# Three batches sorted for the second experts inside the block softmax program, and the first stage's row statistics by batch norm instructions

## The chip, the cores and the metric

The kernel runs on one core of one Trainium2 chip. The metric is the device time of the whole program in microseconds, as the median of several runs. Before the change it is 2717.22 us (three runs, 2714.66 to 2718.54).

Five engines of the core work side by side, each through its own list of instructions: TensorE (PE in the profile; PEld is its weight load), VectorE (DVE), ScalarE (ACT), GpSimd (POOL) and SyncE (SP), which issues most of the DMAs. They meet only at semaphores. Work memory is SBUF, 128 partitions wide, and the matmul results go to the eight banks of PSUM.

## What is computed

The input x has 4 batches of 1024 tokens with 128 features, in float32. Four residual steps follow each other:

```python
x = x + attn_a(layernorm(x))      # one head, sigmoid instead of softmax, q and k normalized by row
x = x + ffn(layernorm(x))         # 8 experts, top 2 by a router
x = x + attn_b(layernorm(x))      # 16 heads of 64, softmax by blocks of 64 keys, see below
x = x + ffn(layernorm(x))         # the same experts and weights again
```

`attn_b` goes over the 16 blocks of keys and divides the running output by the running sum at every block, so each block of keys gets a weight of its own:

```python
m_new = jnp.maximum(m, s.max(axis=-1))
p = jnp.exp(s - m_new[..., None])
alpha = jnp.exp(m - m_new)
l_new = alpha * l + p.sum(axis=-1)
o_new = (alpha[..., None] * o + jnp.einsum('bhnqk,bhkd->bhnqd', p, vj)) / l_new[..., None]
```

The part that the change moves is the head of `ffn`, which is cut here to what decides which expert a token goes to:

```python
xf = _layernorm(x.reshape(-1, Dd), ln_g, ln_b)     # of rows that were normalized once already
logits = xf @ router_w
scores, idx = jax.lax.top_k(logits, K)             # K = 2 of 8
gate = jax.nn.softmax(scores, axis=-1)
```

and each expert begins with a second row norm of xf.

## The kernel before

The program runs stage after stage; X, all 4096 tokens as 32 tiles of 128, stays in SBUF throughout. A batch is 8 tiles (`TPB`).

1. **Sigmoid attention** (`sigmoid_attention`, 0 to 218 us). For each batch 16 equal steps, each one block of keys against half of the queries: scores on TensorE, sigmoid on ScalarE (L321), product with v on TensorE (L276). VectorE makes the next batch ready beside them: it adds the bias to q, k and v (L339), then normalizes q and k and the next batch's tokens with the class `Norm` (L69 to L122). `Norm` sums the rows (L91), takes the mean off (L93), has ScalarE square everything, sums the squares (L104), has ScalarE take the root, and multiplies (L121). Ahead of batch 0 none of this has anything beside it. TensorE turns the weight matrices first (L256) and VectorE copies them (L373); the turned q and k (L232) come last before the first scores. `Fold` prepares the expert weights in the same stage on GpSimd and VectorE.
2. **Sort for the experts** (`sort_tokens`). Batch after batch: statistics of the rows by batch norm instructions (L559, L562), root and inverse (L571 to L575), gain and shift, statistics of the result, its second norm (L753), TensorE's transposes and 8-column matmuls for the logits (L688), the two best of 8 on VectorE, TensorE's triangular matmul for the counts, and the place of each token in its expert's list (L775 to L784). GpSimd then scatters the rows to the DRAM array `f_sorted` with 16 indirect DMAs a batch (L672). After the last batch the block table is made, and `run_experts` loads sorted rows in 39 blocks of 256 (L884).
3. **Experts**, then the **block softmax stage** (`block_softmax_attention`, its slots from 648 to 2283 us), then sort and experts once more (second sort 2325.8 to 2443.7 us), then combining and storing.

The block softmax stage has 32 head pairs, 8 for each batch of tokens, and each pair is worked in 4 slots of 4 query tiles, 128 slots in all, with 4 more to drain. Each engine runs its own list of slots (`slots`), and the slots differ between the engines by what stands between the operations. A slot has four quarters k = 0 to 3. In quarter k TensorE computes the scores of one query tile (L1440), turns a tile of weighted probabilities of the slot three earlier (`LAG = 3`, L1453), and multiplies turned tiles with v (L1420, in quarter 0 for the slot before that). In quarter 1 it makes the output projection (L1465), whose result VectorE adds to X (L1604). VectorE takes block maxima of each score tile (L1581) and the row maximum (L1589), ScalarE the exponential (L1535), VectorE the block sums (L1568). In quarter 0 of the next slot VectorE runs two scans over the 16 blocks (L1591, L1597) and the reciprocal (L1598), in quarter 1 a third scan (L1611), and then GpSimd multiplies the four tiles by the block weights (L1649). ScalarE copies turned tiles (L1523), the attention output (L1517), and computes the fall of the maxima (L1539).

The q, k and v of the next head pair are made in the same slots. TensorE projects into one shared PSUM bank, `misc` (L1397), ScalarE splits the result into a high and a low part, GpSimd finishes the low part (L1643), and SP deals both out to the tiles of the next pair (L1350), 8 DMAs for k. The output projection uses the same bank, one user after the other, by `misc_free`. SP's list of a pair also holds the load of the next tokens and two or three pieces of the zeros that clear `f_sorted` for the second sort: `clear.sync(sp, i, PAIRS - 1)`, 43 pieces over 31 pairs.

GpSimd's list of a slot is, in this order, the low parts of the slot before and the four weighings:

```python
for k in range(GT):
    made = projected((sl - 1) // 8, (sl - 1) % 8, k, sl <= groups)
    if made and made[0] == "qk":
        low(made[1], made[3])
for k in range(GT):
    if (scores or r == 0) and not (isinstance(sl, int) and sl == 0):
        weigh(sl - 1, (r - 1) % 8, k)
```

## Time and profile before

| | before |
|---|---|
| median of 3 runs | 2717.22 us (2714.66 to 2718.54) |
| the profiled execution | 2720.8 us, its span 2719.0 us |
| TensorE busy | 2362.2 us, 87% |
| VectorE busy | 2261.3 us, 83% |
| ScalarE busy | 1610.7 us, 59% |
| GpSimd busy | 1470.1 us, 54% |
| mean granted clock of TensorE | 0.927 |

The span is the time from the first to the last instruction of the profiled execution. Busy shares are an average over stages of very different kind, so the page alone does not tell what bounds any one of them. Its slices do, in part; each digit is the busy share in tenths of one fortieth of the span, and PEclk is the granted TensorE clock in tenths:

```profile
PE   5993199955999999999999999999999999419994
DVE  5537577767999999999999999999999998757775
POOL 0003634423666666667667666766666666363442
PEclk8995599976999999999999999999999999659997
```

The long run of nines in the middle is the block softmax stage. The ones at the fifth and the thirty-sixth digit lie in the two sorts; the first three digits are the sigmoid stage.

### The profile page before, as it was taken

To read this page: it belongs to the slowest core of one execution; us is meant where nothing else is said; L and a number is where in the kernel's file an instruction comes from. 1 tells how busy PE (TensorE), PEld (TensorE's weight loads), DVE (VectorE), ACT (ScalarE), POOL (GpSimd) and SP (SyncE) were. 2 spreads that over 40 slices of the span, in tenths; PEclk is the share of its full clock that TensorE was granted. 3 is DMA by queue.
4 is the path that set the end of the run, shared out by engine and by line. 5 is a ranking of instruction groups with operands and counts; after the bars stand their busy time and mean duration, and the time that the engine had idled before them with its cause. 6 is when DMAs were issued, how large, how long until landed. Compare 5 with 4: busy or idle time off the path is not lost. (4 is left out here: it accounts for less than half of the span.)

```text
span 2719.0 us, 43633 instructions
## 1 busy us (share of the span) xinstructions
PE 2362.2 (87%) x15040; PEld 1805.1 (66%) x15040; DVE 2261.3 (83%) x4472; ACT 1610.7 (59%) x2749; POOL 1470.1 (54%) x1041
## 2 busy tenths in 40 slices
PE   5993199955999999999999999999999999419994
PEld 2543178843777777777777777777777777318883
DVE  5537577767999999999999999999999998757775
ACT  2541033324777777777777777777777776103333
POOL 0003634423666666667667666766666666363442
PEclk8995599976999999999999999999999999659997
DMA  3441156654323423423423433433342340015664
GB/s 97 151 153 70 50 182 185 194 138 122 93 71 88 107 64 86 110 70 79 115 66 85 96 85 78 94 88 74 89 104 64 90 102 1 22 51 184 194 186 156
DMA packets 158314, 281.04 MB, mean 103 GB/s; under 512 B 31340, under 2 KB 100850, under 8 KB 158096
## 3 DMA queue, kind: packets, MB, share of 16 engines
q1 hardware_dynamic: 148432, 259.30, 36.2%
q0 software_dynamic: 9664, 18.97, 2.0%
q8 instruction: 120, 1.97, 0.3%
q14 instruction: 98, 0.80, 0.1%
HBM read 118.14 MB, written 63.31 MB: 67 GB/s over the span
## 5 line engine op out<-in xcount | busy, mean ns | idle before, releaser
L1649 POOL TENSOR_TENSOR b_prob<-b_prob,b_weight 128x1024 f32<-128x1024 f32 x512 | 958.3, 1904 | 542.5 <-DVE b_weight L1611 542.5
L1581 DVE TENSOR_REDUCE b_bmax<-b_score 128x16 f32<-128x1024 f32 x512 | 621.6, 1214 | 67.5 <-PE b_score L1440 49.9
L1535 ACT ACTIVATE b_prob<-b_score,b_neg_m 128x1024 f32<-128x1024 f32 x512 | 580.3, 1133 | 54.9 <-DVE b_neg_m L1589 54.9
L1523 ACT ACTIVATE b_pT<-b_turn 128x512 f32<-128x512 f32 x1024 | 559.8, 608 | 86.2 <-PE b_turn L1453 77.3
L1568 DVE TENSOR_REDUCE b_bsum<-b_prob 128x16 f32<-128x1024 f32 x512 | 605.6, 1202 | 0.0
L1453 PE MATMUL b_turn<-ident,b_prob 128*128 128x128 f32 x4096 | 531.3, 273 | 3.3 <-ACT b_pT L1523 3.3
L1453 PEld LDWEIGHTS b_turn<-ident,b_prob 128*128 128x128 f32 x4096 | 479.7, 141 | 74.1 <-ACT b_pT L1523 3.3
L1440 PE MATMUL b_score<-b_KH,b_QS 128*128 128x512 f32 x1024 | 479.8, 469 | 15.2 <-ACT b_prob L1535 11.8
L1420 PE MATMUL b_acc<-b_pT,b_V 128*64 128x256 f32 x4096 | 470.3, 382 | 0.0
L1440 PE MATMUL b_score<-b_KL,b_QS 128*128 128x512 f32 x1024 | 404.7, 395 | 0.0
L1420 PEld LDWEIGHTS b_acc<-b_pT,b_V 128*64 128x64 f32 x4096 | 282.0, 137 | 151.3 <-issue 21.2
L980 ACT ACTIVATE f_e_act<-f_e_x,f_e_w 128x256 f32<-128x256 f32 x312 | 158.6, 508 | 283.9 <-DVE f_e_x L1033 283.9
L1033 DVE TENSOR_SCALAR f_e_x<-f_e_p,f_e_w 128x256 f32<-128x256 f32 x312 | 167.2, 536 | 158.6 <-PE f_e_p L928 158.5
L1440 PEld LDWEIGHTS b_score<-b_KH,b_QS 128*128 128x128 f32 x1024 | 194.2, 190 | 138.2 <-issue 94.3
L1440 PEld LDWEIGHTS b_score<-b_KL,b_QS 128*128 128x128 f32 x1024 | 195.1, 190 | 42.1 <-issue 14.6
L928 PE MATMUL f_e_p<-f_e_zT,f_e_w 128*128 128x256 f32 x624 | 197.7, 399 | 16.5 <-DMA f_e_w<-f_weights 9.6
L1001 POOL TENSOR_SCALAR f_e_hT<-f_e_hid 128x512 f32<-128x512 f32 x78 | 47.4, 608 | 267.5 <-DVE f_e_hid L1041 267.5
L929 PE MATMUL f_e_p<-f_e_zT,f_e_w 128*128 128x256 f32 x624 | 188.2, 384 | 0.0
L993 POOL DMA_INDIRECT f_outputs<-f_e_y,f_e_dest x156 | 156.1, 1000 | 38.7 <-issue 36.9
L672 POOL DMA_INDIRECT f_sorted<-f_s_zall,f_s_slots x128 | 126.2, 986 | 88.3 <-DVE f_s_slots L784 51.7
L1539 ACT ACTIVATE b_fall<-b_run_max 128x64 f32<-128x64 f32 x128 | 32.9, 257 | 224.9 <-DVE b_run_max L1595 224.9
L939 PEld LDWEIGHTS f_e_py<-f_e_w,f_e_hT 128*128 128x128 f32 x1248 | 150.7, 192 | 8.0 <-issue 3.4
(205 smaller groups left out, 2952.5 us busy)
## 6 DMA issues: line engine op xcount, KB each, us to landing
f_e_w<-f_weights SPq DMA_DIRECT2D x78, 776.0 KB, 4.5
f_sorted<-zeros SPq DMA_DIRECT2D x86, 387.0 KB, 5.7
b_KH<-b_k_high SPq DMA_DIRECT2D x128, 256.0 KB, 4.8
b_KL<-b_k_low SPq DMA_DIRECT2D x128, 256.0 KB, 5.2
b_QS<-b_q_high SPq DMA_DIRECT2D x64, 256.0 KB, 3.8
b_QS<-b_q_low SPq DMA_DIRECT2D x64, 256.0 KB, 4.8
b_hb<-b_hT SPq DMA_DIRECT2D x31, 512.0 KB, 5.2
f_e_z<-f_sorted SPq DMA_DIRECT2D x78, 129.0 KB, 2.2
```

Source lines behind the costliest of these rows:

```text
L928: pe.matmul(p2[deep][:, 0:ROWS], up_w(i, 1, c), zT[i][:], start=True, stop=True).then_inc(x2_done, 1)
L929: pe.matmul(p1[deep][:, 0:ROWS], up_w(i, 0, c), zT[i][:], start=True, stop=True).then_inc(up_done, 1)
L980: act.activation(act2[c % 2][:], x2[c % 2][:], ACT.Silu, bias=bias(i, 1, c)).then_inc(act_ready, 1)
L1033: dve.tensor_scalar(x2[c % 2][:], p2[(HC * i + c) % DEEP][:, 0:ROWS], bias(i, 2, c), bias(i, 3, c), ALU.max, ALU.min).then_inc(x2_ready, 1)
L1420: last = pe.matmul(acc[h * HD:(h + 1) * HD, 0:QT * P], V[par][:, kt, h * HD:(h + 1) * HD], pT(g, kp)[h][:, kk * QT * P:(kk + 1) * QT * P], ...
L1440: last = pe.matmul(score[k % 2][:, c * HALF:(c + 1) * HALF], QS[par][h][:, q * P:(q + 1) * P], Kx[par][h][:, c * HALF:(c + 1) * HALF], sta ...
L1453: last = pe.transpose(turn[h][:, (kk * QT + q) * P:(kk * QT + q + 1) * P], prob[gr % 4][h * QT + q][:, (2 * k + kk) * P:(2 * k + kk + 1) * P],
L1523: act.activation(pT(g, k)[h][:], turn[h][:], ACT.Copy).then_inc(evac, 1)
L1535: act.activation(prob[r % 4][k][:], score[k % 2][:], ACT.Exp, bias=neg_m[r % 2][:, k:k + 1]).then_inc(prob_ready, 1)
L1568: dve.tensor_reduce(bsum[r % 2][:, k, :], prob[r % 4][k][:].rearrange("p (n c) -> p n c", c=KV_BLOCK), AX, ALU.add).then_inc(sum_ready, 1)
L1581: maxima = chain.mark(dve.tensor_reduce(bmax[r % 2][:, k, :], score[k % 2][:].rearrange("p (n c) -> p n c", c=KV_BLOCK), AX, ALU.max))
L1649: pool.tensor_tensor(tile, tile, weight[r % 2][:, k, :].unsqueeze(2).to_broadcast([P, NB, KV_BLOCK]), ALU.mult).then_inc(scaled, 1)
```

## The change

The batch that the softmax stage has finished with is sorted for the second experts while the next batch's heads are being worked. A new class `LateSort` puts one batch's sort into 31 slots. It starts at slot 37 for batch 0 and 32 slots later for each of the next two (`FIRST, EVERY = 37, 32`), and t counts the slots from there. The batches' X is complete by then. The second `sort_tokens` keeps the fourth batch alone (`FIRST = BATCH - 1`, `LEFT = 1`) and the block table. In the slots of one batch stand:

| t | VectorE, end of quarter 0 | other engines |
|---|---|---|
| 0, 1 | 4 row statistics each | |
| 2, 3 | 8 aggregates; variance | |
| 4 | | ScalarE at the slot's end: logarithm and exponential of 8 columns (the inverse root), a table load ahead of each |
| 5 | Newton step and bias, 5 operations | |
| 6, 7 | | ScalarE at the slot's end: 4 row scalings each |
| 8, 9 | | GpSimd at the slot's start: gain; shift |
| 10 to 15 | the same for the second norm | TensorE in quarters 2, 3 of 13: 4 transposes, 4 passes for the logits; ScalarE copies the turned rows (t = 13) and takes logarithm and exponential (t = 14) |
| 14, 18 | copy of 4 tiles' logits out of `misc` | TensorE in 17 as in 13 |
| 19 to 21 | the two best of 8, 12 operations | TensorE in quarter 2 of 21: two matmuls for the counts |
| 22 to 24 | counts, scan, places | ScalarE at the end of 22, 23: 4 row scalings each |
| 25 to 30 | | GpSimd at the slot's start: 3, 3, 2, 3, 3, 2 scatters, and twice the row numbers |

Three more things change. `f_sorted` is cleared in 86 pieces of half the size, within the first 12 pairs of the softmax stage, because the scatters now begin in slot 62; the same smaller pieces clear the array for the first sort. Both runs of the experts share one set of semaphores. In the first stage `Norm` is gone: `RowNorm`, which the sorts use, does both norms with batch norm instructions, q's and k's statistics one tile behind the bias add, and ScalarE no longer squares.

The diff, cut to its core:

```diff
-SQUARE_AT, ROOT_AT, FOLD_AT = 8, 11, 13
+ROOT_AT, FOLD_AT = 10, 13
...
+        x_norm, qk_norm = RowNorm(sb, "x_norm"), RowNorm(sb, "qk_norm", 2 * TPB)
+        var_ready, std_ready = sem("var_ready"), sem("std_ready")
...
+                def qk_stats(b, j):
+
+                    dve.wait_ge(qkv_taken, TPB * b + j + 1)
+                    for a in range(2):
+                        last = dve.bn_stats(qk_norm.parts[:, 2 * j + a, :], qkv[b % 2][:, j, a, :])
+                    return last
...
+                        if j:
+                            qk_stats(b, j - 1)
+                    qk_norm.from_parts(dve, chain, qk_stats(b, TPB - 1), 1.0, EPS).then_inc(var_ready, 1)
...
                 add_bias(0)
-                norms(0)
+                qk_rows(0)
+                x_variance(1)
...
-    DEEP = 6
+    DEEP = 3
...
+    FIRST = BATCH - 1 if late else 0
+    LEFT = BATCH - FIRST
...
+class LateSort:
...
+    FIRST, EVERY = 37, 32
...
+    def when(self, sl):
+
+        n, t = divmod(sl - self.FIRST, self.EVERY)
+        return (n, t) if 0 <= n < BATCH - 1 else (0, -1)
...
+        if t == 8:
+            if n == 0:
+                pool.wait_ge(self.loaded, 48)
+            pool.wait_ge(self.normal, n + 1)
+            pool.tensor_tensor(data, data, self.gain[:].unsqueeze(1).to_broadcast(wide), ALU.mult).then_inc(self.scaled, 1)
+        if t == 9:
+            pool.wait_ge(self.scaled, n + 1)
+            pool.tensor_tensor(data, data, self.shift[:].unsqueeze(1).to_broadcast(wide), ALU.add).then_inc(self.xf_ready, 1)
...
+        if 25 <= t < 31:
+            k, third = divmod(t - 25, 3)
+            for i in range(3 * third, min(3 * third + 3, TPB)):
+                pool.indirect_dma_start(out=self.sorted_rows, out_offset=bass.IndirectOffsetOnAxis(ap=self.slots[:, k, i:i + 1], axis=0),
+                                        in_=self.rows[:, i, :], in_offset=None).then_inc(self.moved, 16)
...
+        if t in (13, 17) and k == 2:
+            misc_free()
+            if half == 0:
+                pe.wait_ge(self.xf_ready, n + 1)
+            for i in range(4):
+                last = pe.transpose(self.misc[:, i * P:(i + 1) * P], self.rows[:, 4 * half + i, 0:D], self.ident[:])
+            last.then_inc(self.turned, 1)
+            last_use[0] = (self.xfT_ready, 2 * n + half + 1)
+        if t in (13, 17) and k == 3:
+            misc_free()
+            if n == 0 and half == 0:
+                pe.wait_ge(self.loaded, 48)
+            for i in range(4):
+                last = pe.matmul(self.misc[:, i * self.E8:(i + 1) * self.E8], self.xfT[:, i * P:(i + 1) * P], self.rw[:],
+                                 start=True, stop=True)
+            last.then_inc(self.routed, 1)
+            last_use[0] = (self.logits_taken, 2 * n + half + 1)
+        if t == 21 and k == 2:
+            misc_free()
+            pe.wait_ge(self.picked_ready, n + 1)
...
+            pe.matmul(self.misc[:, 0:NE], self.before[:], flat, start=True, stop=True)
+            pe.matmul(self.misc[:, NE:2 * NE], self.ones[:], flat, start=True, stop=True).then_inc(self.counted, 1)
+            last_use[0] = (self.counts_taken, n + 1)
...
+        if t in (4, 14):
+            m = 2 * n + (1 if t == 14 else 0)
+            act.wait_ge(self.measured, m + 1)
+            act.activation(self.fix[:], self.var[:], ACT.Ln).then_inc(self.inverse, 1)
+            act.wait_ge(self.inverse, 2 * m + 1)
+            act.activation(self.rstd[:], self.fix[:], ACT.Exp, scale=-0.5).then_inc(self.inverse, 1)
+        if t in (6, 7):
...
+            for i in range(4 * (t - 6), 4 * (t - 6) + 4):
+                last = act.activation(self.rows[:, i, 0:D], self.X[:, n * TPB + i, :], ACT.Identity,
+                                      scale=self.rstd[:, i:i + 1], bias=self.bias[:, i:i + 1])
...
+        if t in (22, 23):
...
+        if t in (0, 1):
+            if t == 0:
+                dve.wait_ge(wo_taken, 32 * (n + 1))
+            self.statistics(dve, chain, lambda i: self.X[:, n * TPB + i, :], t)
+        if t == 2:
+            self.aggregate(dve, chain)
+        if t == 3:
+            self.variance(dve, chain, 1.0 + EPS, EPS * EPS)
+        if t == 5:
+            self.correct(dve, chain, 2 * n)
...
+        if t in (10, 11):
...
+        if t in (14, 18):
+            half = (t - 14) // 4
+            dve.wait_ge(self.routed, 2 * n + half + 1)
+            dve.tensor_copy(self.logits[:, 4 * half:4 * half + 4, :],
+                            self.misc[:, 0:4 * E8].rearrange("p (j e) -> p j e", e=E8)).then_inc(self.logits_taken, 1)
+        if t == 19:
...
+            link(dve.tensor_reduce(self.top[:, 0, T], self.logits[:], AX, ALU.max))
+            link(dve.tensor_tensor(self.equal[:], self.logits[:], wide(self.top[:, 0, T]), ALU.is_equal))
+            link(dve.tensor_tensor(self.equal[:], self.equal[:], rev, ALU.mult))
+            link(dve.tensor_reduce(self.first_of[:], self.equal[:], AX, ALU.max))
+        if t == 20:
+            link(dve.tensor_tensor(self.picked[:, 0], self.equal[:], wide(self.first_of[:]), ALU.is_equal))
...
+        if t == 21:
...
+        if t == 22:
+            NE = TPB * E8
+            dve.wait_ge(self.counted, n + 1)
+            dve.tensor_copy(self.within[:], self.misc[:, 0:NE].rearrange("p (n e) -> p n e", e=E8))
...
+        if t == 23:
+            dve.wait_ge(self.counts_taken, n + 1)
+            link(dve.tensor_tensor_scan(flat(self.prefix), flat(self.first_zero), flat(self.per_tile), 0.0, ALU.mult, ALU.add))
...
+        if t == 24:
+            link(dve.tensor_tensor(self.within[:], self.within[:], self.per_tile[:].rearrange("p e n -> p n e"), ALU.add))
...
+                dve.wait_ge(self.moved, 32 * TPB * n)
+            dve.tensor_copy(self.slots[:], self.slot_f[:]).then_inc(self.slots_ready, 1)
...
+CLEAR_IN = 12
+PLACE_AT = 0
...
-                    clear.sync(sp, i, PAIRS - 1)
+                    if i < CLEAR_IN:
+                        clear.sync(sp, i, CLEAR_IN)
...
+                        late.tensor(pe, sl, k, misc_free, last_use)
...
+                        if k == 2:
+                            late.scalar_turned(act, sl)
...
+                    late.scalar(act, sl)
...
+                        if k == PLACE_AT:
+                            late.vector(dve, chain, sl, wo_taken)
...
+                    late.pool(pool, sl)
```

The order of VectorE in the softmax stage, at the end of the first quarter of slot 56 (t = 19) and the beginning of the second. `b_score` is the score tile, `b_run_max` and `b_run_sum` the running block values, `b_misc` the shared bank. Before:

```order
L1591 SCALAR_TENSOR_TENSOR b_run_max<-b_first_low,b_bmax 128x64
L1568 TENSOR_REDUCE b_bsum<-b_prob 128x16 x2
L1595 TENSOR_TENSOR b_run_max<-b_run_max,b_neg_m 128x64
L1597 SCALAR_TENSOR_TENSOR b_run_sum<-b_first_least,b_bsum 128x64
L1598 RECIPROCAL b_inv_l<-b_run_sum 128x64
L1581 TENSOR_REDUCE b_bmax<-b_score 128x16
L1586 TENSOR_TENSOR b_inv_l<-b_inv_l,b_fall 128x64
L1589 TENSOR_REDUCE b_neg_m<-b_bmax 128x1
```

and now, where `l_top` and the `b_l_` names are the late sort's own:

```order
L1857 SCALAR_TENSOR_TENSOR b_run_max<-b_first_low,b_bmax 128x64
L1834 TENSOR_REDUCE b_bsum<-b_prob 128x16 x2
L1861 TENSOR_TENSOR b_run_max<-b_run_max,b_neg_m 128x64
L1863 SCALAR_TENSOR_TENSOR b_run_sum<-b_first_least,b_bsum 128x64
L1864 RECIPROCAL b_inv_l<-b_run_sum 128x64
L1041 TENSOR_REDUCE l_top<-b_l_logits 128x8
L1042 TENSOR_TENSOR b_l_equal<-b_l_logits,l_top 128x64
L1043 TENSOR_TENSOR b_l_equal<-b_l_equal,b_l_rev 128x64
L1044 TENSOR_REDUCE b_l_first_of<-b_l_equal 128x8
L1847 TENSOR_REDUCE b_bmax<-b_score 128x16
L1852 TENSOR_TENSOR b_inv_l<-b_inv_l,b_fall 128x64
L1855 TENSOR_REDUCE b_neg_m<-b_bmax 128x1
```

Four operations of the sort stand between the reciprocal and the maxima of the second score tile.

ScalarE, from the last exponential of slot 41 (t = 4) to the output copy of slot 42. `b_turn` is the bank of turned probabilities, `b_oT` the attention output. Before:

```order
L1535 ACTIVATE b_prob<-b_score,b_neg_m 128x1024
L1523 ACTIVATE b_pT<-b_turn 128x512 x2
L1535 ACTIVATE b_prob<-b_score,b_neg_m 128x1024
L1539 ACTIVATE b_fall<-b_run_max 128x64
L1517 ACTIVATE b_oT<-b_acc 128x256
```

and now:

```order
L1800 ACTIVATE b_prob<-b_score,b_neg_m 128x1024
L951 ACT_TABLE_LOAD
L951 ACTIVATE b_l_fix<-b_l_var 128x8
L953 ACT_TABLE_LOAD
L953 ACTIVATE b_l_rstd<-b_l_fix 128x8
L1786 ACTIVATE b_pT<-b_turn 128x512 x2
L1800 ACTIVATE b_prob<-b_score,b_neg_m 128x1024
L1804 ACTIVATE b_fall<-b_run_max 128x64
L1780 ACTIVATE b_oT<-b_acc 128x256
```

Two table loads and two operations on 8 columns stand between the two slots.

GpSimd in slots 61 to 65 of the softmax stage (the last of t = 24 to t = 28 for batch 0). `b_k_low` is the low part that SP deals out. Before:

```order
L1649 TENSOR_TENSOR b_prob<-b_prob,b_weight 128x1024 x4
L1643 TENSOR_TENSOR b_k_low<-b_k_low,b_k_high 128x512 x2
L1649 TENSOR_TENSOR b_prob<-b_prob,b_weight 128x1024 x12
L1643 TENSOR_TENSOR b_q_low<-b_q_low,b_q_high 128x512 x2
```

and now, with the scatters as `DMA`:

```order
L1917 TENSOR_TENSOR b_prob<-b_prob,b_weight 128x1024 x4
L891 IOTA b_l_rows 128x8
L897 DMA f_sorted<-b_l_rows,b_l_slots 33024x129 x3
L1911 TENSOR_TENSOR b_k_low<-b_k_low,b_k_high 128x512 x2
L1917 TENSOR_TENSOR b_prob<-b_prob,b_weight 128x1024 x4
L897 DMA f_sorted<-b_l_rows,b_l_slots 33024x129 x3
L1917 TENSOR_TENSOR b_prob<-b_prob,b_weight 128x1024 x4
L897 DMA f_sorted<-b_l_rows,b_l_slots 33024x129 x2
L1917 TENSOR_TENSOR b_prob<-b_prob,b_weight 128x1024 x4
L891 IOTA b_l_rows 128x8
L897 DMA f_sorted<-b_l_rows,b_l_slots 33024x129 x3
L1911 TENSOR_TENSOR b_q_low<-b_q_low,b_q_high 128x512 x2
```

The first three scatters stand ahead of the low parts of k, the others ahead of a slot's weighings.

## Rows read from the trace of the kernel before

**Rows 1.** Busy by stretch: length, PE, PEld, DVE, ACT, POOL, clock, DMA share, GB/s.

```profile
46.10:218.40 172.30, 164.41 (x568) 89.14 (x568) 75.69 (x127) 73.60 (x108) 11.39 (x7) 0.96 0.39 139
647.60:2283.10 1635.50, 1614.40 (x11182) 1230.31 (x11183) 1554.64 (x2402) 1260.95 (x2060) 1094.04 (x627) 1.00 0.36 85
2325.80:2443.70 117.90, 26.61 (x112) 23.94 (x112) 83.58 (x368) 13.17 (x23) 64.85 (x74) 0.51 0.12 37
```

**Rows 2.** Timeline, second sort: start, length, engine, line, operation, [wait before it].

```profile
2325.89 1.64 DVE L559 BATCH_NORM_STATS2 f_s_xn_parts<-X 128x6 f32<-128x128 f32 x8 [0.32 <-PEq L1321]
...
2350.25 0.20 DVE L571 RECIPROCAL f_s_xn_rstd<-f_s_xn_std 128x8 f32<-128x8 f32 x1
...
2393.17 0.19 DVE L571 RECIPROCAL f_s_xn_rstd<-f_s_xn_std 128x8 f32<-128x8 f32 x1
...
2413.01 0.17 DVE L784 CAST f_s_slots<-f_s_slot_f 128x16 uint32<-128x16 f32 x1
...
2433.89 0.96 POOL L672 DMA_INDIRECT f_sorted<-f_s_zall,f_s_slots  x1 [0.31 <-issue]
...
2443.73 0.40 SPq L884 DMA_DIRECT2D f_e_z<-f_sorted  x1
```

**Rows 3.** Timeline, first block maximum of slots 64, 66, 67 and 68.

```profile
1469.31 1.23 DVE L1581 TENSOR_REDUCE b_bmax<-b_score 128x16 f32<-128x1024 f32 x1
...
1495.65 1.23 DVE L1581 TENSOR_REDUCE b_bmax<-b_score 128x16 f32<-128x1024 f32 x1
...
1508.43 1.21 DVE L1581 TENSOR_REDUCE b_bmax<-b_score 128x16 f32<-128x1024 f32 x1
...
1521.04 1.23 DVE L1581 TENSOR_REDUCE b_bmax<-b_score 128x16 f32<-128x1024 f32 x1
```

**Rows 4.** VectorE groups, 1500 to 2000 us: busy us, mean ns, idle before.

```profile
L1581 DVE TENSOR_REDUCE b_bmax<-b_score 128x16 f32<-128x1024 f32 x156 | 189.5, 1215 | 19.2 <-PE b_score L1440 13.6
...
L1591 DVE TENSOR_TENSOR_SCAN b_run_max<-b_first_low,b_bmax 128x64 f32<-128x64 f32 x38 | 37.5, 988 | 0.0
...
L1597 DVE TENSOR_TENSOR_SCAN b_run_sum<-b_first_least,b_bsum 128x64 f32<-128x64 f32 x39 | 10.9, 279 | 0.0
```

**Rows 5.** Groups of VectorE instructions in the second sort.

```profile
L559 DVE BATCH_NORM_STATS2 f_s_zn_parts<-f_s_xf 128x6 f32<-128x128 f32 x32 | 6.6, 279 | 0.1
L562 DVE BATCH_NORM_AGGREGATE f_s_zn_both<-f_s_zn_parts 128x2 f32<-128x6 f32 x32 | 2.6, 153 | 0.1
...
L753 DVE TENSOR_SCALAR f_s_zall<-f_s_xf,f_s_zn_both,f_s_zn_rstd 128x128 f32<-128x128 f32 x32 | 8.9, 366 | 0.1
...
L780 DVE TENSOR_TENSOR f_s_per_tile<-f_s_per_tile,f_s_place 128x64 f32<-128x64 f32 x4 | 0.9, 224 | 0.1
```

**Rows 6.** Timeline of GpSimd in a slot of the softmax stage.

```profile
1497.57 2.51 POOL L1643 TENSOR_TENSOR b_k_low<-b_k_low,b_k_high 128x512 fp32r<-128x512 f32 x2
...
1503.30 7.49 POOL L1649 TENSOR_TENSOR b_prob<-b_prob,b_weight 128x1024 f32<-128x1024 f32 x4 [3.22 <-DVE b_weight L1611]
```

**Rows 7.** TensorE: eight transposes, softmax stage; the logits' group, second sort.

```profile
1503.30 1.03 PE L1453 MATMUL b_turn<-ident,b_prob 128*128 128x128 f32 x8
...
L688 PE MATMUL f_s_route<-f_s_rw,f_s_xfT 128*128 128x8 f32 x64 | 14.3, 362 | 2.7 <-ACT f_s_xfT L707 2.7
```

**Rows 8.** ScalarE: table load, its follower, two slot starts, row scalings.

```profile
76.23 1.28 ACT L321 ACT_TABLE_LOAD   x1
78.27 1.13 PE L276 MATMUL a_acc<-a_AT,a_qkv 128*128 128x512 f32 x2 [0.97 <-ACT a_AT L321]
...
1487.03 0.26 ACT L1539 ACTIVATE b_fall<-b_run_max 128x64 f32<-128x64 f32 x1 [1.11 <-DVE b_run_max L1595]
...
1513.33 0.26 ACT L1539 ACTIVATE b_fall<-b_run_max 128x64 f32<-128x64 f32 x1 [2.33 <-DVE b_run_max L1595]
...
L1181 ACT ACTIVATE b_prob<-b_prob,gates 128x128 f32<-128x128 f32 x32 | 9.8, 392 | 23.8 <-DMA b_prob<-f_outputs 23.8
```

**Rows 9.** SP's last deal of K; its page row; a stretch's DMA load.

```profile
1507.14 1.23 SPq L1350 DMA_DIRECT2D b_KL<-b_k_low  x1
...
b_KL<-b_k_low SPq DMA_DIRECT2D x128, 256.0 KB, 5.2
...
1503.00:1506.00 3.00, 3.00 (x22) 2.54 (x21) 2.68 (x6) 2.90 (x5) 2.70 (x2) 1.00 1.00 201
```

**Rows 10.** Timeline of the first stage up to the turned q and k.

```profile
5.33 1.22 DVE L91 TENSOR_REDUCE a_ln_sums<-X 128x8 f32<-128x1024 f32 x1 [4.39 <-DMA X<-in_L_attn_a_x]
10.70 1.09 PE L256 MATMUL a_ring<-ident,a_wnat 128*128 128x128 f32 x4 [10.70 <-DMA a_ls<-in_L_attn_a_layerscale]
...
13.03 0.68 DVE L373 COPY a_wT<-a_ring 128x512 f32<-128x512 f32 x1
...
23.79 1.25 DVE L339 TENSOR_TENSOR a_qkv<-a_ring,a_bqkv 128x384 f32<-128x384 f32 x2 [0.32 <-PE a_ring L222]
...
31.70 2.88 DVE L93 TENSOR_TENSOR a_hn<-X,a_ln_mean 128x1024 f32<-128x1024 f32 x1
...
41.68 3.77 PE L232 MATMUL a_ring<-ident,a_qkv 128*128 128x128 f32 x16 [17.24 <-DVE a_qkv L121]
```

## What I predict, and how it is worked out

> **What bounds the kernel now.** I read the views in this order. First the table of busy time by stretch, to see which stages there are and what fills them [rows 1]: in the block softmax stage TensorE is busy 1614 of 1635 us at full clock and VectorE 1555, so two engines are nearly full. In the second sort TensorE is busy 27 of 118 us at half the clock and VectorE 84, with GpSimd second. Then the timeline of that sort [rows 2]. VectorE begins batch 0 at 2325.89; its later batches start at 2350.25 and 2393.17, two periods of 21.5 us apart, and the places of the last batch are out at 2413.18. GpSimd scatters 16 columns for each batch and finishes at 2434.85; the experts' first load is issued at 2443.73. So each batch of the sort is worth one VectorE period, and the scatter of the last one and about 9 us of landing and stage change stand behind it whatever the number of batches.
>
> Next I asked which of the two full engines sets the pace of the softmax stage. The first maximum of slots 64, 66, 67 and 68 starts at 1469.31, 1495.65, 1508.43 and 1521.04 [rows 3]: two slots of 13.17 us, one of 12.78 and one of 12.61, 51.7 for a head pair. In 500 us VectorE's maxima waited 19.2 us, 13.6 of them for TensorE's scores [rows 4]. At 39 slots this is 0.5 and 0.35 us a slot. The 12.61 us slot has no such wait, so that is what a slot costs VectorE alone; four of them are 50.4, and a pair has 51.7 - 50.4 = 1.3 us free on VectorE. TensorE has less. The stage is a tie: what is added to either engine shows, less 0.3 us a slot.
>
> **The change, part by part.**
>
> *Second sort, three batches fewer.* It removes three VectorE periods, 3 x 21.4 = 64.2 us [rows 2]. The batch that stays also drops the statistics of a following batch, 1.64 + 0.64 + 0.17 us [rows 2, 5], some 2.4, and pays 0.3 for a root that had been hidden. GpSimd's 16 scatters cost 1.27 us each (0.96 busy and 0.31 between), 20 us, and start as soon as the places are out: they ended 21.7 us after 2413.18 before, and had a backlog of 0.3. Sum: -66 us. The bounds are -62 (the scatter starts late, as its first one did) and -67.
>
> *VectorE inside the softmax slots.* For each of three batches the work stands behind the reciprocal at the end of a slot's first quarter, in slots 0 to 24 after slot 37 + 32n. Prices [rows 5]: 16 statistics at 6.6/32 = 0.21 us, 16 aggregates at 2.6/32 = 0.08, some ten linked operations on 8 columns that follow each other by 0.20, and some twenty on 32 to 128 columns at 0.22 to 0.33. By slot this is 0.9, 0.9, 0.7, 0.1, 0, 1.0; then 0.9, 0.9, 0.7, 0.1, 0.2, 1.0 in slots 10 to 15; 0.2 in 18; and 1.0, 1.0, 0.9, 0.4, 0.9, 1.0 in 19 to 24. That is 3.6 + 4.0 + 5.2 = 12.8 us a batch. Behind each piece waits the second quarter's maximum, behind it ScalarE's exponential, and behind that the scores of the fourth quarter. The free 0.3 us a slot and about 0.7 us that TensorE is ahead absorb part: I take 1.3 in the first cluster, 1.3 in the second, 2.5 in the third, 5 us a batch. At no cover it is 12.8, at full cover 1.
>
> *TensorE inside the slots.* Eight transposes at 1.03/8 = 0.13, 16 passes of an 8-column matmul at 14.3/64 = 0.22 at half the clock and so about 0.11 [rows 7], and four passes for the counts: 3.1 us a batch in three slots. TensorE has nothing free there, so it shows in full, except that it lets VectorE catch up. Twice a batch the output projection must also wait until VectorE has copied the logits out of the shared bank, and once for the counts: 0.4 to 0.7 us each, 1.5.
>
> *ScalarE.* The logarithm and the exponential are in different tables: 12 table loads at 1.28 [rows 8] stand at six slot ends, 3.1 us each time with the two small operations. ScalarE waits 1.11 us there after a slot with high and low copies, 2.33 after one without [rows 8]. What is late next is the copy of the attention output and then the projection: I take 1.8 us a batch, between 0 and 4. The 16 row scalings a batch cost 9.8/32 = 0.31 us each, 1.2 us a slot, and go into that idle time.
>
> Here is the first place where the Trainium skill speaks against the change. The rows show a load of 1283 ns with the next sigmoid at its end, 77.52, and TensorE waiting 0.97 us for it [rows 8]; no further gap is seen. The skill (ScalarE: Activation LUTs, What ACT_TABLE_LOAD costs) gives the same 1283 ns and adds a drain of about 1380 ns to every switch. By it six pairs would hold ScalarE 16.6 us longer in all, and the sum below would be some 13 us worse; it is a rival below, with the price taken from the rows.
>
> *GpSimd and what is queued behind it.* Two row passes at 1.9 us and 16 scatters at 1.27 in six slots per batch. GpSimd has 7.49 us of weighing and up to 2.5 of low parts in a slot, and idles 3.2 us before the weighing [rows 6]. The worst slots get 4.1 us more and run 1 to 2 us over; the weighed tiles are read two slots later, so this is covered. But those passes and scatters stand ahead of the low parts of K, behind which SP deals K to the next pair. The last of eight deals was issued at 1507.14 and such a deal lands in 5.2 us [rows 9], about 1512.5; the next pair's scores start near 1519.8, 1.2 us ahead of its first maximum at 1521.04 [rows 3]. That is 7 us of room against 4 to 5 us of delay. I take 0 for it.
>
> A second place for the skill: two scans of one shape, both with two inputs in SBUF, take 988 ns on line 1591 and 279 ns on line 1597 [rows 4]; the long one runs while GpSimd weighs. The skill (SBUF: State Buffer, Who interferes with whom) says that a VectorE instruction with two SBUF inputs contends with a GpSimd one that reads SBUF, and that the loser blocks. The trace agrees.
>
> By those two rows, 0.7 us each time: where GpSimd runs later than before, in slots 8, 9, 25, 26, 28 and 29 of a batch, its operations now lie beside the short scans and the two-input products at the end of the first quarter. One or two are hit in each of the six, 0 to 9 us a batch; I take four hits, 2.8 us.
>
> Softmax stage in all, for a batch: 5 + 3.1 + 1.5 + 1.8 + 2.8 = 14.2. The waits overlap: while TensorE waits for one engine the others catch up, and I count 80%: 11.3 a batch, +34 us. Lower bound 14 (TensorE's own 9.4 and 1.5 a batch), upper 65: VectorE's 38.4 and TensorE's 9.4 uncovered, and ScalarE's six pairs at 3.1 all shown, 66.
>
> *Clearing in 12 pairs, in 86 half pieces.* The bytes are the same. Each pair gets 7 or 8 pieces, 1.4 MB, ahead of the next load of tokens: at 201 GB/s [rows 9] that is 7 us, against 2 to 4 before, and the load is needed two quarters into the next pair, some 10 us after its start. Covered: 0.
>
> *First stage.* The row squares leave ScalarE, but the steps of 1.7 us ran on beside them; only the two table loads cost TensorE anything (0.97 us shown, [rows 8]), and they stay. So the gain is at the start. The copy of the turned weights waited for the first norm until 13.03; TensorE's transposes are done at 11.79 [rows 10], and eight statistics, eight aggregates, the root and eight scalings (1.64 + 0.64 + 0.17 + 0.4 + 1.0 + 2.2 = 6.1 from 5.33) end at 11.4: 1.2 us gained. Then, from the end of the last bias add at 25.04 to the transposes at 41.68, 16.6 us pass. What stays is the last statistics 0.45, 16 aggregates 1.3, the variance, root and inverse 1.7 and 16 scalings at 8.9/32 = 0.28, 4.4: 7.9. The interleaved statistics add 1.2, and GpSimd's fold stands beside the scalings: it stretched one pass from 1.22 to 2.88 us before [rows 10], so 1.5 to 4 for it. That makes 10.6 to 13, and a gain of 5.4; less 0.6, since the next batch's rows now come just behind it. Sum: -6, between -8 and -4.
>
> **The sum.** -66 + 34 - 6 = -38 us. The profiled execution took 2720.8 us (span 2719.0), 3.6 over the median of 2717.2; the difference carried over gives 2717.2 - 38 = 2679 us.
>
> **The rivals.** *VectorE hides it.* The free 1.3 us of a pair and the room at the second quarter would take nearly all; TensorE's 9.4 us, 4.5 for the bank and 2 for the rest show. For it: VectorE's maxima wait for scores in three of four slots [rows 3, 4]. Against it: up to 5.2 us in six slots in a row, with 2 us free. Softmax +16: 2661 us.
>
> *It runs in series.* Each piece on VectorE, the copies out of the shared bank and the table pairs show in full. For it: the 12.61 us slot without a wait, and TensorE at 99%. Against it: three slots of a pair have a wait to give. Softmax +62: 2707 us.
>
> *Table switches cost twice what their rows show.* If what follows the load is also held back 1.3 us, a pair costs 5.7 instead of 3.1: +12 on the forecast, 2691 us. The first stage's sigmoids speak against it [rows 8].
>
> *The clock falls (slower than before).* TensorE stands at 1.2 GHz in both sorts, where it is busy 23% [rows 1], and at 2.4 in the softmax stage. If the new gaps in the loaded slots bring it down there, a slot's 12 us of TensorE work become 24. Six slots per batch at the low level would be 3 x 6 x 12 = 216 us less the overlap; break-even is at three slots in all above the forecast (38/12). Half of them, less the overlap, give 2679 + 100 = 2780. Against it: with 1 us lost of 13 TensorE stays over 90% busy, and the first stage kept 0.96 of the clock at 95% [rows 1].
>
> *The move does not shorten the sort*, because the one batch left waits for something that the other three hid (the load of gain and shift, the root). It is at most 2 us by the first batch's own timeline [rows 2], so it is in the range and no case of its own.
>
> **Chances.** Forecast, 2667 to 2692: 0.50. VectorE hides it: 0.20. In series: 0.16. Tables: 0.09. Clock: 0.05, of which 0.03 end above 2722. Likeliest time 2679, range 2656 to 2701: the forecast's own bounds widened by the two next cases, leaving out half of the serial one. A measurement of this kernel tells 0.2%, 5.4 us, from no change. Faster by more than that: 0.94; within it: 0.02; slower: 0.04.
>
> **What would show it.** The sort after the softmax stage is 118 - 66 = 52 us from first statistics to first expert load, with 16 scatters. The four-slot period stays 51.7 in pairs 1 to 8 and grows in pairs 9 to 15, 17 to 23, 25 to 31, most around slots 56 to 61; TensorE's idle time names ScalarE's exponentials there. The first scores of stage one start at 40 instead of 46.1. If a pair before slot 37 is longer, the clearing is not covered; if the first scores of a pair wait for K's deals, GpSimd's queue is not. A granted clock under 1.0 in slots 56 to 61 would prove the slow rival. The forecast is wrong if the softmax stage grows by less than 20 or more than 50 us.

## The result, and the profile after it

The changed kernel takes **2684.46 us** (median of 6 runs, 2684.13 to 2687.65) against 2716.86 us before (median of 6, 2714.66 to 2720.18); two more executions of the changed kernel on record took 2684.42, the profiled one, and 2690.82 us. The ratio is 0.9882, with a 95% interval of 0.9870 to 0.9895: 32.4 us faster. The forecast was 2679 us, with a range of 2656 to 2701.

The first view is the page of the changed kernel, its busy times and three of its groups (columns: busy us, mean ns | idle time before it and what ended that):

```profile
span 2682.6 us, 44016 instructions
PE 2357.0 (88%) x15040; PEld 1792.3 (67%) x15040; DVE 2262.8 (84%) x4665; ACT 1621.8 (60%) x2803; POOL 1482.4 (55%) x1060
...
L1847 DVE TENSOR_REDUCE b_bmax<-b_score 128x16 f32<-128x1024 f32 x512 | 620.3, 1211 | 37.6 <-PE b_score L1702 23.7
L1800 ACT ACTIVATE b_prob<-b_score,b_neg_m 128x1024 f32<-128x1024 f32 x512 | 582.4, 1137 | 95.2 <-DVE b_neg_m L1855 94.8
...
L1702 PE MATMUL b_score<-b_KH,b_QS 128*128 128x512 f32 x1024 | 473.7, 463 | 26.3 <-ACT b_prob L1800 25.1
```

Over the page of before, VectorE is idle less before its maxima (37.6 us instead of 67.5, of which TensorE's scores ended 23.7 instead of 49.9), and ScalarE's exponentials wait more for VectorE (95.2 instead of 54.9). By these waits VectorE sets the pace more often than before. The stretches that answer to [rows 1]:

```profile
40.99:216.10 175.11, 162.15 (x568) 89.08 (x568) 74.25 (x307) 67.07 (x103) 11.36 (x6) 0.96 0.48 136
642.00:2316.40 1674.40, 1633.56 (x11267) 1237.57 (x11267) 1619.79 (x2605) 1292.29 (x2138) 1143.23 (x681) 1.00 0.35 84
2359.20:2407.80 48.60, 6.60 (x28) 5.98 (x28) 24.98 (x109) 5.35 (x8) 17.07 (x26) 0.53 0.08 25
```

| | forecast | measured in the two traces |
|---|---|---|
| second sort, first statistics to the first expert load | -66 | 117.8 -> 48.6 us: -69.3 |
| softmax stage, first maximum of slot 0 to that of slot 127 | +34 | 1635.5 -> 1674.3 us: +38.9 |
| everything ahead of slot 0 (first stage, first sort, first experts) | -6 | 647.6 -> 642.1 us: -5.5 |
| everything else | 0 | -0.5 |
| sum | -38 | -36.4 |

So the sum of the two traces is met within 2 us. The other 4 us between 36.4 and 32.4 belong to the traces of before: the first execution lay 3.6 us over its median. A second profiled execution of it is below. The 5.5 us ahead of slot 0 hide a miss: the first stage is 2.2 us shorter and the first sort 0.1, and the other 3.2 stand in the first experts' stage, for which the forecast had nothing.

That the sum is right does not mean that its terms are. The length of a slot repeats to 0.02 us in the unloaded slots [rows 3], so one can subtract. The table gives, for one full batch (the second), how much longer than 13.17, 13.17, 12.78 or 12.61 us its slots were, worked out from the starts of their first maxima, in the changed kernel and in the experiments that follow. The last column is the growth of the whole stage over before. The row of scan_late has to be read with care: its edit makes the fourth slot of every pair shorter by 0.36 us, loaded or not, and a batch has eight of them.

| us | t 0-7 | t 8, 9 | t 10-13 | t 14-18 | t 19-24 | t 25-31 | batch | stage |
|---|---|---|---|---|---|---|---|---|
| after | 1.5 | 2.6 | 1.3 | 1.3 | 2.6 | 5.1 | 14.5 | 38.9 |
| scatter_between | 1.5 | 2.6 | 1.3 | 1.3 | 2.6 | 4.1 | 13.5 | 37.5 |
| rows_moved | 1.6 | 0.0 | 1.0 | 1.3 | 2.6 | 5.1 | 11.6 | 30.0 |
| both_moved | 1.6 | 0.0 | 1.0 | 1.3 | 2.6 | 0.2 | 6.8 | 20.3 |
| scan_late | 0.8 | 0.0 | 0.6 | 1.1 | 1.3 | -0.7 | 3.1 | 5.4 |
| tensor_twice | 1.5 | 2.6 | 2.7 | 2.7 | 2.6 | 5.1 | 17.2 | 46.8 |
| no_tables | 1.2 | 2.6 | 1.3 | 1.3 | 2.6 | 5.1 | 14.2 | 38.7 |

More than half of a batch's 14.5 us, 7.7, stands in the slots in which only GpSimd has something of the sort to do (t = 8, 9 and 25 to 31). The first two batches cost 14.7 and 14.5 us, the third 9.1: most of its scatters fall into the four slots that drain the pipeline.

What happens there is seen in slot 62 (t = 25), 14.73 us long instead of 12.78. First VectorE's timeline, then GpSimd's:

```profile
1452.97 1.16 DVE L1847 TENSOR_REDUCE b_bmax<-b_score 128x16 f32<-128x1024 f32 x1
1454.05 2.34 DVE L1852 TENSOR_TENSOR b_inv_l<-b_inv_l,b_fall 128x64 f32<-128x64 f32 x1
...
1456.92 1.19 DVE L1847 TENSOR_REDUCE b_bmax<-b_score 128x16 f32<-128x1024 f32 x1
...
1450.14 1.08 POOL L897 DMA_INDIRECT f_sorted<-b_l_rows,b_l_slots  x1 [0.29 <-POOL b_l_rows L891]
1451.52 0.97 POOL L897 DMA_INDIRECT f_sorted<-b_l_rows,b_l_slots  x1 [0.30 <-issue]
1452.80 0.96 POOL L897 DMA_INDIRECT f_sorted<-b_l_rows,b_l_slots  x1 [0.30 <-issue]
1453.78 2.52 POOL L1911 TENSOR_TENSOR b_k_low<-b_k_low,b_k_high 128x512 fp32r<-128x512 f32 x2
```

The product of L1852 has 64 columns and takes 0.21 us as a rule. Here it starts 0.27 us after GpSimd's two low parts, which the three scatters have pushed back by 4 us, and ends at 1456.39, 0.1 us after them. That is 2.1 us more than it takes as a rule, and the row maximum (L1855), the exponential and the next scores stand behind it. Slot 45 (t = 8) shows it for the row pass. VectorE's two operations first, then GpSimd's pass and low parts:

```profile
1223.27 1.12 DVE L1861 TENSOR_TENSOR b_run_max<-b_run_max,b_neg_m 128x64 f32<-128x64 f32 x1
1224.32 1.38 DVE L1863 TENSOR_TENSOR_SCAN b_run_sum<-b_first_least,b_bsum 128x64 f32<-128x64 f32 x1
...
1222.12 2.19 POOL L878 TENSOR_TENSOR b_l_rows<-b_l_rows,b_l_gain 128x1024 f32<-128x1024 f32 x1 [1.16 <-ACT b_l_rows L960]
1224.27 2.53 POOL L1911 TENSOR_TENSOR b_q_low<-b_q_low,b_q_high 128x512 fp32r<-128x512 f32 x2
```

The subtraction (L1861) ends 0.1 us after the pass, though the first low part follows the pass at once; the scan behind it ends 0.15 us after that first low part. So here each operation waited for one GpSimd instruction, 0.9 and 1.1 us, and in slot 62 one operation waited for two. What decides between the two is not shown.

The same shows in the shortest, median and longest of four two-input operations of the stage, first of before, then of after:

```profile
L1591 DVE TENSOR_TENSOR_SCAN b_run_max<-b_first_low,b_bmax x128: 279/1091/1556, 657.7 to 2295.8; 128x64 f32<-128x64 f32 x128
L1586 DVE TENSOR_TENSOR b_inv_l<-b_inv_l,b_fall x128: 207/215/225, 662.2 to 2300.0; 128x64 f32<-128x64 f32 x128
L1595 DVE TENSOR_TENSOR b_run_max<-b_run_max,b_neg_m x128: 207/211/260, 660.2 to 2298.9; 128x64 f32<-128x64 f32 x128
L1597 DVE TENSOR_TENSOR_SCAN b_run_sum<-b_first_least,b_bsum x128: 276/278/282, 660.3 to 2299.1; 128x64 f32<-128x64 f32 x128
```

```profile
L1857 DVE TENSOR_TENSOR_SCAN b_run_max<-b_first_low,b_bmax x128: 278/1226/1564, 652.2 to 2329.1; 128x64 f32<-128x64 f32 x128
L1852 DVE TENSOR_TENSOR b_inv_l<-b_inv_l,b_fall x128: 206/215/2343, 656.6 to 2333.4; 128x64 f32<-128x64 f32 x128
L1861 DVE TENSOR_TENSOR b_run_max<-b_run_max,b_neg_m x128: 205/211/1164, 654.6 to 2332.3; 128x64 f32<-128x64 f32 x128
L1863 DVE TENSOR_TENSOR_SCAN b_run_sum<-b_first_least,b_bsum x128: 274/278/1382, 654.8 to 2332.4; 128x64 f32<-128x64 f32 x128
```

Summed over the stage, the scan of the running maximum (L1857) is 24.3 us longer than before, L1852 10.9, L1863 6.5 and L1861 5.1: 46.8 us of waiting inside instructions. The sort's own work on VectorE is only 39.7 us.

### The profile page after: what moved, and what is told of

Its sections match the earlier page's. It is cut to its first block and busy times, and to the rows that moved or that the text cites. A ratio compares the mean times of both kernels' runs of the same rounds, so it can differ in the third digit from the quotient of the medians.

```text
span 2682.6 us, 44016 instructions
## 1 busy us (share of the span) xinstructions
PE 2357.0 (88%) x15040; PEld 1792.3 (67%) x15040; DVE 2262.8 (84%) x4665; ACT 1621.8 (60%) x2803; POOL 1482.4 (55%) x1060
## 5 line engine op out<-in xcount | busy, mean ns | idle before, releaser
L1847 DVE TENSOR_REDUCE b_bmax<-b_score 128x16 f32<-128x1024 f32 x512 | 620.3, 1211 | 37.6 <-PE b_score L1702 23.7
L1800 ACT ACTIVATE b_prob<-b_score,b_neg_m 128x1024 f32<-128x1024 f32 x512 | 582.4, 1137 | 95.2 <-DVE b_neg_m L1855 94.8
L1702 PE MATMUL b_score<-b_KH,b_QS 128*128 128x512 f32 x1024 | 473.7, 463 | 26.3 <-ACT b_prob L1800 25.1
L1250 POOL DMA_INDIRECT f_outputs<-f_e_y,f_e_dest x156 | 156.1, 1000 | 38.7 <-issue 36.9
L1196 PE MATMUL f_e_py<-f_e_w,f_e_hT 128*128 128x128 f32 x1248 | 152.1, 275 | 3.1 <-DVE f_e_y L1278 3.1
```

Source lines behind the costliest of these rows:

```text
L1196: last = pe.matmul(py[:, q * D:(q + 1) * D], hT[i][:, c, q * P:(q + 1) * P], down_w(i, c), start=c == 0, stop=c == HC - 1)
L1702: last = pe.matmul(score[k % 2][:, c * HALF:(c + 1) * HALF], QS[par][h][:, q * P:(q + 1) * P], Kx[par][h][:, c * HALF:(c + 1) * HALF], sta ...
L1800: act.activation(prob[r % 4][k][:], score[k % 2][:], ACT.Exp, bias=neg_m[r % 2][:, k:k + 1]).then_inc(prob_ready, 1)
L1847: maxima = chain.mark(dve.tensor_reduce(bmax[r % 2][:, k, :], score[k % 2][:].rearrange("p (n c) -> p n c", c=KV_BLOCK), AX, ALU.max))
```

## The experiments

My theory (theory 1): VectorE's operations with two inputs in SBUF are held while GpSimd works through tensors in SBUF, and the late sort moved GpSimd's work beside them. The rivals are that GpSimd has too much to do in these slots and weighs late (theory 2), and that the stage simply pays for added work wherever it stands (theory 3).

**The kernel before once more**, nothing changed.

> The kernel before once more, for a second profiled execution of it. The traces of before and after differ by 36.4 us and the medians by 32.4. If the 4 us between are chance of the one profiled execution, this one ends near the median (span 2714 to 2717), and one stage in it is shorter by about 4 us than in the first profile. If profiling itself costs the 4 us, its span is 2719 again and the same in every stage.

Its span was 2717.4 us, 1.6 less than the first, which is neither of the two expectations in full. The stages differ by up to 2 us from the first trace and not in one direction: the last experts and the end took 273.4 us instead of 275.3, the first stage 0.8 us more. The softmax stage was 1635.47 us against 1635.48. So what lies ahead of slot 0 or behind the second sort is known to 2 us from one trace, and the softmax stage to 0.1.

**The late sort switched off**, all else as changed.

```diff
-        n, t = divmod(sl - self.FIRST, self.EVERY)
-        return (n, t) if 0 <= n < BATCH - 1 else (0, -1)
+        return 0, -1
...
-        gated_experts(nc, X, ident, w, folded, choices, shared, sems, 1, late)
+        gated_experts(nc, X, ident, w, folded, choices, shared, sems, 1)
```

> The changed kernel with the late sort switched off: no batch is sorted in the softmax slots and the second sort does all four; the new first stage and the clearing in 12 pairs stay. My sum: the first stage is worth 5.5 us and the clearing 0, so 2716.9 - 5.5 = 2711 us (2709 to 2713), a head pair is 51.7 us everywhere, and the late sort by itself is worth 2711 - 2684.5 = 27 us. Rival, the denser clearing costs time in the first 12 pairs: 2713 to 2717 and pairs over 51.7 us there.

Measured: 2713.7 us, ratio 0.9989 (0.9980 to 0.9999), 3.9 us under before, at the edge of what can be told. Its trace has a span of 2710.8 us, slot 0 at 640.5 instead of 647.6, and slots of 13.17, 13.17, 12.78 and 12.61 us throughout, the first 12 pairs among them. The clearing in 12 pairs is free, and the late sort by itself is worth 2713.7 - 2684.5 = 29 us.

**Scatters behind the low parts.**

```diff
+    def pool_scatter(self, pool, sl):
...
                                 low(made[1], made[3])
+                    late.pool_scatter(pool, sl)
                     for k in range(GT):
```

> The changed kernel with the scatters of a slot issued behind the low parts instead of ahead of them, still ahead of the weighings. Theory 1, VectorE's operations with two SBUF inputs are held up by the low parts that the scatters push beside them: the product with the fall of the maxima, up to 2.34 us long now, goes back under 0.3 in slots 62, 65 and 66, these slots shrink from 14.73, 14.01 and 14.40 us to about 13.0, 13.3 and 12.8, and the kernel gains 8 to 10 us: 2675. Theory 2, GpSimd has too much to do in these slots and its weighing comes late for TensorE: the same work is in the slot, the weighing starts even later, and the time is 2684 to 2688. Theory 3, it is VectorE's own added work: no change, 2684.

Measured: 2682.75 us, stage -1.4 us. The 2675 of theory 1 is missed, and neither theory alone has what happened. Slots 62 and 65 went to 12.79 and 13.19 us, as theory 1 says. But slots 63 and 66 grew, to 14.09 and 16.12. In slots 62 and 65 the row numbers and three scatters need 4.0 us between low parts and weighing, the weighings end later (the condition of theory 2), and the next slot's scan meets them. This is slot 66:

```profile
1501.51 3.98 DVE L1860 TENSOR_TENSOR_SCAN b_run_max<-b_first_low,b_bmax 128x64 f32<-128x64 f32 x1
...
1495.37 7.48 POOL L1920 TENSOR_TENSOR b_prob<-b_prob,b_weight 128x1024 f32<-128x1024 f32 x4
1502.82 2.52 POOL L1914 TENSOR_TENSOR b_k_low<-b_k_low,b_k_high 128x512 fp32r<-128x512 f32 x2
1505.50 1.01 POOL L900 DMA_INDIRECT f_sorted<-b_l_rows,b_l_slots  x1 [0.16 <-issue]
```

A scan of 0.28 us took 3.98. It began during the fourth weighing and ended 0.15 us after the second low part. It did not get its turn between the three GpSimd instructions, only when GpSimd had a gap. TensorE was not waiting for weighed tiles: none of its waits in the stage names GpSimd. So the late weighing costs through the same conflict, and theory 2 falls as a cause of its own.

**The two row passes in slots without low parts.**

```diff
-        if t == 8:
+        if t == 7:
...
-        if t == 9:
+        if t == 10:
...
-        if t in (6, 7):
+        if t in (5, 6):
...
-        if t in (10, 11):
+        if t in (11, 12):
```

> The changed kernel with GpSimd's two passes over the rows (gain, shift) moved from t = 8 and 9, where low parts stand behind them, to t = 7 and 10, where none do; ScalarE's first row scalings one slot earlier, the second statistics one later. The work on every engine stays the same. Theory 1 (contention at the second SBUF input): slots 45 and 46 shrink from 13.98 and 14.63 us to about 13.2 and 12.8, and 7 to 8 us are gained in all: 2677. Theory 3 (added work in a full stage): a slot pays wherever the work stands, 2684.

Measured: 2676.26 us; ratio to before 0.9845 (0.9829 to 0.9862). Slots 45 and 46 are 13.19 and 12.78 us, the unloaded lengths within 0.02 us, and the stage is 8.9 us shorter with the same instructions. Theory 3 falls for GpSimd's work.

**Both, with at most two scatters in a slot with low parts.**

```diff
+        shares = {25: (0, 0, 2), 26: (0, 2, 5), 27: (0, 5, 8)}
+        if n < BATCH - 2:
+            shares.update({28: (1, 0, 2), 29: (1, 2, 4), 30: (1, 4, 6), 31: (1, 6, 8)})
+        else:
+            shares.update({28: (1, 0, 3), 29: (1, 3, 6), 30: (1, 6, 8)})
```

> The changed kernel with GpSimd's two row passes in slots without low parts (t = 7 and 10) and the scatters behind the low parts, two at most in a slot with low parts, three in one without, so that no weighing is late (for the first k 2, 3, 3 in t = 25 to 27, for the second 2, 2, 2, 2 in t = 28 to 31). The scatters behind the low parts with three in every slot gained only 1.4 us: slots 62 and 65 were cured, but their late weighings held the scan of the next slots for 1.5 and 3.2 us. Theory 1 (VectorE's two-input operations are held while GpSimd works without a gap): t = 25 to 31 cost under 1.5 us a batch instead of 5.2, t = 8 and 9 nothing instead of 2.6, so 38.9 - 8.9 - 8 = 22 us for the softmax stage and 2667 us. Rival (too much work for GpSimd in these slots wherever it stands): t = 25 to 31 stay at 4 to 5 us, 2676.

Measured: 2666.61 us (ratio 0.9819, 0.9806 to 0.9832), stage +20.3 instead of +38.9. The scatters cost 0.2 us a batch instead of 5.1.

**The scan behind the block sums**, on top of that.

```diff
-                            m_i = chain.mark(dve.tensor_tensor_scan(flat(run_max), flat(first_low), flat(bmax[nr % 2]), 0.0, ALU.add, ALU.max))
                             block_sums(n, nr, GT - 2)
                             block_sums(n, nr, GT - 1)
+                            m_i = chain.mark(dve.tensor_tensor_scan(flat(run_max), flat(first_low), flat(bmax[nr % 2]), 0.0, ALU.add, ALU.max))
```

> The kernel of both_moved, and in every slot VectorE's scan of the running maximum stands behind the two block sums instead of ahead of them. Ahead of them it lies beside GpSimd's last weighing and takes 0.75 to 1.23 us instead of 0.28. Behind them it should take 0.28 in the slots without low parts and 0.75 to 1 in those with. If VectorE sets the pace, a pair loses 0.3 to 1.0 us and a loaded slot 0.5: 2640 to 2655. If TensorE's 99% set it, nothing is gained in the unloaded pairs and a few us in the loaded ones: 2660 to 2666.

Measured: **2649.01 us** (2647.28 to 2651.83), ratio to before 0.9754 (0.9741 to 0.9767). It beats both kernels of this case: 67 us under the one, 35 under the other. The scan's group between 650 and 2280 us, first in both_moved, then here:

```profile
L1864 DVE TENSOR_TENSOR_SCAN b_run_max<-b_first_low,b_bmax 128x64 f32<-128x64 f32 x125 | 141.3, 1130 | 0.0
```

```profile
L1866 DVE TENSOR_TENSOR_SCAN b_run_max<-b_first_low,b_bmax 128x64 f32<-128x64 f32 x126 | 77.0, 611 | 0.0
L1868 DVE TENSOR_TENSOR b_run_max<-b_run_max,b_neg_m 128x64 f32<-128x64 f32 x126 | 38.4, 305 | 4.3
```

VectorE saves 64 us in the scan and gives 10 back in the subtraction behind it. The softmax stage is 14.9 us shorter than in both_moved; the other 2.7 us between the medians lie outside it, where single traces differ by as much.

**The same edit in the kernel before.**

> The kernel before with nothing changed but VectorE's scan of the running maximum behind the two block sums. In the kernel with the late sort it gained 17.6 us: 0.39 us in every unloaded pair and the rest in the loaded slots. If the unloaded gain is a property of the softmax stage, each of the 32 pairs loses 0.39 us here: 2717 - 12.5 = 2704. If it only takes back what the late sort had cost, the time stays at 2717.

Measured: 2704.49 us, ratio 0.9951 (0.9934 to 0.9968). The softmax stage is 13.3 us shorter, 0.36 in the fourth slot of each pair (12.25 instead of 12.61) and a little elsewhere. So 13.3 of the 14.9 us that scan_late took from the stage are to be had without the late sort, and only 1.6 are specific to the loaded slots. Against this kernel, which has the moved scan too, the stage of scan_late is 18.7 us longer, 1640.9 us against 1622.1. That is what the late sort still costs there, not the 5.4 of the table.

**TensorE's part twice.**

```diff
-            for i in range(4):
+            for i in (0, 1, 2, 3, 0, 1, 2, 3):
...
-            for i in range(4):
+            for i in (0, 1, 2, 3, 0, 1, 2, 3):
```

> The changed kernel with TensorE's share of the late sort doubled: every transpose of the rows and every pass for the logits is done twice (same output). The forecast took TensorE's 3.1 us a batch as shown in full; the trace has slots 50 and 54 at +0.01. If VectorE sets the pace in the loaded slots, the doubled work is hidden too, at most 0.5 us in each of the six slots: 2684 to 2688. If TensorE's work counts in full, it adds 1.4 us in each: 2693.

Measured in one execution: 2690.2 us, stage +7.9 over the changed kernel. Both expectations had half of it. The first maxima of slots 50 and 51 in the changed kernel and then here:

```profile
1287.92 1.23 DVE L1847 TENSOR_REDUCE b_bmax<-b_score 128x16 f32<-128x1024 f32 x1
...
1300.71 1.22 DVE L1847 TENSOR_REDUCE b_bmax<-b_score 128x16 f32<-128x1024 f32 x1
```

```profile
1286.96 1.23 DVE L1847 TENSOR_REDUCE b_bmax<-b_score 128x16 f32<-128x1024 f32 x1
...
1301.09 1.23 DVE L1847 TENSOR_REDUCE b_bmax<-b_score 128x16 f32<-128x1024 f32 x1 [1.05 <-PE b_score L1702]
```

The first helping of transposes and logits fits into slot 50 (12.79 us, as unloaded); the second shows in full (14.13 us, and VectorE waits 1.05 us for TensorE). Slots 50, 54 and 58 are the third of a pair, the only one in which TensorE projects nothing for the next pair. It had room there for the first 1.4 us, though the trace of before has it busy 12.68 us of 12.78 in such a slot (columns: length, TensorE busy, clock, DMA share, GB/s):

```profile
1495.65:1508.43 12.78, 12.68 (x94) 1.00 0.57 123
```

**No table switches.** The two operations behind the loads become copies, so the inverse root is left out and the sorted rows are not the reference's.

```diff
-            act.activation(self.fix[:], self.var[:], ACT.Ln).then_inc(self.inverse, 1)
+            act.activation(self.fix[:], self.var[:], ACT.Copy).then_inc(self.inverse, 1)
...
-            act.activation(self.rstd[:], self.fix[:], ACT.Exp, scale=-0.5).then_inc(self.inverse, 1)
+            act.activation(self.rstd[:], self.fix[:], ACT.Copy, scale=1e-3).then_inc(self.inverse, 1)
```

> The changed kernel with the logarithm and the exponential of the late norms replaced by two scaled copies, which need no other table: 12 table loads fewer. The inverse root is left out, so the sorted rows are not the reference's. The forecast took 1.8 us a batch for them, 1.4 after overlap, and the rival 5.7 us a pair. The trace has +0.82 in slot 42 (t = 5), which also has VectorE's 1.0 us of correction, and +0.63 in slot 51 (t = 14). If the loads are hidden, slot 42 stays at 13.5 to 13.6 and slots 51 and 52 at +0.6 and +0.1: 2684. If they are what makes these slots long, both fall to under +0.2: 2680. If they cost twice, more than 12 us are gained.

Measured in one execution: 2684.79 us, no gain. Slot 42 lost 0.7 us and slot 43 took 0.4 back; slot 51 kept its +0.63. That is 0.3 us a batch, so twelve table loads of 1.28 us cost the kernel under 1 us; in the stage as a whole even this is covered by slots 62 and 63, 0.7 us longer in this trace.

**Half of the fourth batch's scatters**, with half of its rows left out of the second experts.

> The changed kernel with every other scatter of the fourth batch left out, 8 instead of 16 (half of its rows are missing in the experts). GpSimd's drain at the end of a sort took 5.28 us after 64 scatters and 1.35 after 16, about 0.083 each. If the number of scatters sets it, it takes 0.7 us here, and the second sort is 8 x 1.27 + 0.65 = 10.8 us shorter: 2684.5 - 10.8 = 2674. If it is the wait for the last scatter, it stays at 1.35 and the sort is 10.1 us shorter.

Measured in one execution: 2672.8 us; the second sort took 37.9 us instead of 48.6. GpSimd's drain at the end of a sort, in before (64 scatters), after (16) and here (8); the columns are shortest, median and longest in ns:

```profile
L638 POOLq DRAIN  x1: 5279/5279/5279, 2436.4 to 2436.4; - x1
```

```profile
L614 POOLq DRAIN  x1: 1350/1350/1350, 2404.4 to 2404.4; - x1
```

```profile
L614 POOLq DRAIN  x1: 697/697/697, 2393.1 to 2393.1; - x1
```

0.083, 0.084 and 0.087 us for each scatter of the sort: the number of scatters sets it. The experts' stage, with 78 indirect DMAs of GpSimd's, ends with a drain of 6.42 us in the changed kernel, 0.082 each, and its softmax stage, with 48, with one of 4.30. The softmax stage of before, which has none, ends with a drain of 7.91 us, but this one begins together with the last four weighings, which take 7.48.

## Why the prediction came out right, and which of its steps did not

*Second sort, forecast -66, between -62 and -67: -69.3.* The mechanism was right. VectorE needed 22.8 us from its first statistics to the places, and GpSimd 20.9 from there to the last scatter. What I had as "about 9 us of landing and stage change whatever the number of batches" was wrong: 3.9 us of it were GpSimd's drain, which has a price per scatter and went from 5.28 to 1.35 us. That takes the time out of my bounds by 2 us.

*VectorE inside the slots, own work 12.8 us a batch, 5 of it showing: met as a sum.* The sort's instructions take 13.2 us a batch. The three clusters are longer by 1.2 (t = 0 to 7 without the tables, from no_tables), 1.3 and 2.6 us, 5.1 in all, where I had 1.3, 1.3 and 2.5. But this is not own work alone. Where the scan is moved (scan_late against before_scan_late) the third cluster costs 1.6 us instead of 2.6, and the first two 1.6 and 1.0, as in both_moved. So about 1 us of the third was a held scan. And the 12.61 us slot, which I had read as what a slot costs VectorE alone, held such a wait too: with the scan moved it takes 12.25.

*TensorE, 3.1 us a batch shown in full: wrong.* It showed nothing in slots 50 and 54 (+0.01 us). Slot 58, with the passes for the counts, grew by 0.77 us, just as slot 57, where only VectorE has work of the sort. I took the busy share of 99% for a lack of room. All three slots in which the sort uses TensorE are those without a projection, which the code of before says and its busy times hide. The doubling shows that the next 1.4 us would have cost in full.

*The shared bank, 1.5 us a batch:* 1.26 stand in slots 51 and 55, behind the logits. That it is the bank was not tried.

*ScalarE, 1.8 us a batch: too much.* It is 0.3, 0.7 in slot 42 less the 0.4 of slot 43, and the whole kernel gains nothing without the loads. The rival with double price falls with it. The Trainium skill (ScalarE: Activation LUTs, What ACT_TABLE_LOAD costs) adds a drain of about 1380 ns to each switch. Neither the time nor the rows show the 16.6 us that I worked out from it: behind slot 41 the two loads, 1.28 us each, start at 1181.12 and 1182.64, and the operations behind them at 1182.41 and 1183.93, 0.01 us after their ends.

*Contention with GpSimd, 2.8 us a batch, at most 9: the term that was mis-sized.* It shows 7.7 us a batch in the slots of GpSimd's work. In most slots of the clusters, where VectorE's work moves the next scan, that scan is also 0.3 to 0.7 us longer, part of it covered. I had seen the mechanism in [rows 4] and priced a hit by the mean excess of a scan, 0.7 us. But that scan meets only the end of a weighing. A hit lasts until a GpSimd instruction ends, and not always the first: it cost 0.8 to 1.1 us behind one, 1.5 to 2.1 behind two low parts, 3.7 behind a weighing and two low parts. And I looked for hits on the scans alone; the dearest was on the product of L1852. The Trainium skill (SBUF — State Buffer, SBUF: two separate sides) says that of a VectorE operation with two SBUF inputs and a GpSimd one that reads SBUF the first to start gets the shared port pair for the whole instruction, and the other fully blocks. The trace agrees in slot 45, and goes further in slot 62 and in slot 66 of scatter_between: there the wait went on over the next GpSimd instruction too.

*The discount of 20% for overlapping waits* had nothing left to take: the growths of the slots have any overlap in them already, and they add up to 14.5 us.

So for a full batch 3.1 for TensorE and 1.5 for ScalarE were too much, 4.9 for contention too little, and 2.8 was taken off for an overlap that did not happen. The third batch gave 5.4 us back, since most of its scatters lie in the four draining slots, which I had not counted. Three full batches would have been near +44. That +34 came near +38.9 is in good part luck: errors of both signs cancelled. One sign was missed too: the growth was to be most around slots 56 to 61, and half of it stands in slots 45, 46 and 62 to 66.

*GpSimd's queue and the deals of K: 0, right.* No score waited for a deal of K. The weight loads of the scores did wait for the deals of Q's low part, 14.7 us in 26 waits instead of 4.0 in 10, in pairs of unchanged length too, so no cost of it is seen. The matmuls' own waits in the stage name ScalarE, for 2.3 us the copy of the counts, and for 1.1 VectorE's addition to X. *Clearing: 0, right* (no_late). *The clock* stayed at 1.00 through the softmax stage.

*First stage, -6: too much.* The first scores start at 40.99 us instead of 46.14, forecast 40. The first half of it failed: the copy of the weights started at 12.88 us, not 11.8, since TensorE's transposes of the weights began a microsecond later, behind the last load. The second half was as forecast:

```profile
12.88 0.69 DVE L335 COPY a_wT<-a_ring 128x512 f32<-128x512 f32 x1 [1.48 <-PE a_ring L200]
...
28.66 1.85 DVE L531 TENSOR_TENSOR a_qk_norm_rstd<-a_qk_norm_rstd,a_qk_norm_square 128x16 f32<-128x16 f32 x1
30.54 5.92 DVE L318 TENSOR_SCALAR a_qkv<-a_qkv,a_qk_norm_both,a_qk_norm_rstd 128x128 f32<-128x128 f32 x16
...
36.52 3.77 PE L176 MATMUL a_ring<-ident,a_qkv 128*128 128x128 f32 x16 [11.98 <-DVE a_qkv L318]
40.99 1.98 PE L183 MATMUL a_score<-a_qkT 128*128 128x512 f32 x4 [0.69 <-ACT a_qkT L246]
```

From 25.27, the end of the last bias add, to 36.52 are 11.3 us, inside the 10.6 to 13 of the forecast, and the fold's pass took its share (L531, two inputs of 16 columns, 1.85 us). By the end of the stage, only 2.2 of the 5.1 us were left in this trace; in the traces of nine kernels with the new stage the first sort begins at 213.8 to 216.4 us, in three with the old at 218.4 to 219.3. The medians of no_late give 3.9 us for everything but the late sort, the first experts' stage included, where I had 6. So the first stage kept about a third of its term, and that the 6 us ahead of slot 0 were met is luck. What takes the rest, and why the first experts' stage is 2 to 4 us shorter in most traces with the new code, stays open.

## What to carry to other kernels

When work is put into a full pipeline, ask not only how busy each engine is, but which instruction of one engine will lie beside which of another. In this kernel the same instructions cost 38.9 us in one arrangement and 20.3 in another. Leave VectorE's short two-input operations a place in which GpSimd is idle, since a boundary between two of its instructions was not always enough, and put the added GpSimd work where such an operation is not next. When a repair helps the loaded slots, try it in the kernel without the load as well: the moved scan gained 13.3 of its 14.9 us there. Before calling an engine full by its busy share, look slot by slot at what it is given: where the pattern has a lighter slot, added work may be free there, up to a point that doubling it finds.

## What the runs showed of the hardware

A two-input VectorE instruction of 64 columns took 0.21 us alone, 2.34 beside two back-to-back GpSimd instructions, and another of 0.28 us took 3.98 beside three. In slot 45 the same kinds of operation got their turn after one GpSimd instruction. GpSimd's instructions kept their length: over the stage a low part has a median of 1.28 us and a weighing of 1.90, before and after. GpSimd's drain at the end of a sort took 0.083 to 0.087 us for each indirect DMA in it. And of a TensorE busy 99% by the trace, 1.4 us in a slot of 12.8 were free.
